# Attention with both heads of a pair in one tile: 64-row matmul pairs, values projected ahead, denominators inverted in a column

## The chip, the cores and the metric

The kernel runs on all 8 cores of one Trainium2 chip. The cores do not talk to each other: core c takes batch c // 2 and owns one half of its 1024 tokens. A core's engines are TensorE (PE in the profile, with its weight loads as PEld), VectorE (DVE), ScalarE (ACT), GpSimd (POOL) and SyncE (SP), which here only issues DMAs. The metric is the device time of the slowest core in microseconds, the median of several runs. All matrix data are float32; the type called fp32r is what one-pass matmuls read.

## What is computed

A macaron block: half a feed-forward layer, attention, half a feed-forward layer, each with a residual and behind a layer norm. The change is in the attention:

```python
qkv = x @ qkv_w + qkv_b                      # x: (4, 1024, 128), 16 heads of 64
q, k, v = ...                                # (batch, head, token, 64)
q, k = _rope(q, k, S, D)                     # rotary embedding on pairs of columns
attn = softmax(einsum('bhqd,bhkd->bhqk', q, k) / 8)
out = einsum('bhqk,bhkd->bhqd', attn, v)     # heads side by side: 1024 columns
return out @ out_w + out_b                   # x = x + this
```

The feed-forward is a mixture of 64 experts (8 chosen for each token by a sigmoid gate) plus a shared one. The kernel computes it densely, two experts at a time, first for all 1024 tokens of the batch, after the attention for the 512 that the core owns.

## The kernel before

Three stages follow each other: `ffn_stage` (1024 tokens), `attention_stage`, `ffn_stage` (512 tokens). Each engine has its own program, written out in order, and semaphores tie them together. Nothing reorders work: an instruction that waits holds up all that stand behind it on its engine.

**Precision.** A product with a float32 result is made of three one-pass matmuls: each operand is split into a high part (rounded to fp32r, a copy on ACT) and a low part (the difference, on DVE or POOL), and high x high, low x high and high x low are summed in PSUM.

**Units and steps.** The 16 heads go through in 8 units of two heads. A unit's main part is 8 steps (KB = 8), one for each block of 128 keys; the step counter g runs through all units (unit U starts at g = 8U), and all engines run `for g in range(FIRST, LAST)`. In a step PE makes the scores of 128 keys by 512 own queries for both heads (`scores`, into the two banks of `st`), ACT takes the exponential of both (`exps`, 128x1024 into a ring `p` of four), PE multiplies it with the values (`values`, into `o_ps`), and POOL adds it to the denominators (`sum_step`, seven sums a unit, `acc`). `st` has one buffer: scores of step g wait for the exponential of step g - 1, so scores and exponentials alternate.

**Ahead of the main part.** Tables fix at which step each piece of the unit to come is done. `ITEM_AT` = [-5, -3, -1, 0, 2] gives the steps of the projections: keys 0 to 511, queries, keys 512 to 1023, and the two halves of the values. A key or query item goes: `project` (PE, 3 matmuls), `raw_rows` (ACT, bias, into `t`), `swap` (SP, four DMAs that exchange rows for the rotary embedding), `rope_terms` (DVE, one product of 128x1024, two steps after), `add` (POOL, 128x512 into `r`), `high_parts` (ACT, two steps of two copies of 64x512) and `low_parts` (DVE, two subtractions of 64x512). For each head the tile `k1` holds the high part in its own 64 rows and the low part in the other 64, `k2`, `q1`, `q2` likewise, so that two matmuls of 128 rows give all three products; one spare row of `k2` and `q2` brings in the (negated) maximum. The values' items are projected, biased (ACT), transposed (PE) and copied out (ACT).

**Maxima.** Softmax's maxima come from a separate product with queries on partitions: 16 tiles of 128x512 a unit (`tile_scores` on PE, `tile_max` on DVE, in steps 2 to 6 of the unit before), then `turn_max` transposes the 128 maxima of each of four query tiles into a row (PE), and `row` copies it (ACT).

**Denominators.** `denominators` (PE, step 10 of the unit, that is step 2 of the next) multiplies `acc` with ones, so that the sum lands on 64 partitions of `d_ps`; `reciprocals` (DVE) inverts it in four pieces of 128x128, and `normalise` (DVE) multiplies. `output` (PE) projects units 0 to 5 during the last unit, and units 6 and 7 at the end; the last unit is normalised in four pieces.

The lines that matter: L703 sum, L733 low parts, L782 split of projection weights, L791 add, L833 high parts, L843 raw rows, L867 exponential, L928 rotary product, L934 maxima, L938 their negation, L947 reciprocals, L965 normalisation, L1034 maxima matmuls, L1048 turned maxima, L1062 and L1063 scores, L1074 values, L1085 denominators, L759 and L760 swap DMAs.

## Time and profile before

| | us |
|---|---|
| median of 3 runs (lowest, highest) | 583.71 (582.45, 585.92) |
| span of the profiled execution, slowest core | 581.3 |
| spans of the eight cores | 575.7 to 581.3 |
| attention, from its first instructions to its last | 183.6 to 482.4 |
| first exponential starts | 230.1 |
| last exponential ends | 473.3 |
| busy over the whole span | PE 83%, DVE 76%, POOL 65%, ACT 60% |

A row of busy time counts an instruction from its start to its end, also while it waits for a port. A matmul's end is modelled and includes a tail that overlaps the next one: back-to-back matmuls start 0.23 us apart and are shown as 0.40 long. Idle time of an engine before an instruction is put down to what released it last.

### The profile page before, as it was taken

To read this page: it belongs to the slowest core of one execution; us is meant where nothing else is said; L and a number is where in the kernel's file an instruction comes from. 1 tells how busy PE (TensorE), PEld (TensorE's weight loads), DVE (VectorE), ACT (ScalarE), POOL (GpSimd) and SP (SyncE) were. 2 spreads that over 40 slices of the span, in tenths; PEclk is the share of its full clock that TensorE was granted. 3 is DMA by queue.
4 is the path that set the end of the run, shared out by engine and by line. 5 is a ranking of instruction groups with operands and counts; after the bars stand their busy time and mean duration, and the time that the engine had idled before them with its cause. 6 is when DMAs were issued, how large, how long until landed. Compare 5 with 4: busy or idle time off the path is not lost. (4 is left out here: it accounts for less than half of the span.)

```text
span 581.3 us, 6662 instructions; the slowest of 8 cores (575.7 to 581.3 us)
## 1 busy us (share of the span) xinstructions
PE 483.1 (83%) x1954; PEld 311.5 (54%) x1954; DVE 441.6 (76%) x669; ACT 346.9 (60%) x557; POOL 377.2 (65%) x247
## 2 busy tenths in 40 slices
PE   1849999999994367898988879798887983889996
PEld 0536887777773244444544444444543541667884
DVE  4687898888876578778798989979898454876663
ACT  2734666666554375777575848577673323757773
POOL 1473999999986522677577776677578341526664
PEclk9987999999998657999899989999999995979998
DMA  5117666654512412111101010010100004069970
GB/s 168 37 33 167 180 162 172 173 149 125 130 38 57 133 33 55 32 36 33 27 15 46 19 48 22 18 36 19 30 8 0 1 1 142 29 145 254 216 150 20
DMA packets 27060, 45.87 MB, mean 79 GB/s; under 512 B 5328, under 2 KB 16592, under 8 KB 26896
## 3 DMA queue, kind: packets, MB, share of 16 engines
q1 hardware_dynamic: 27024, 45.45, 31.0%
q8 instruction: 16, 0.26, 0.2%
q14 instruction: 20, 0.16, 0.1%
HBM read 38.48 MB, written 0.66 MB: 67 GB/s over the span
## 5 line engine op out<-in xcount | busy, mean ns | idle before, releaser
L238 POOL TENSOR_TENSOR ffn_h_lo<-ffn_h,ffn_h_hi 128x512 fp32r<-128x512 f32 x91 | 130.9, 1448 | 49.8 <-ACT ffn_h_hi L302 49.7
L703 POOL TENSOR_TENSOR attn_acc<-attn_acc,attn_p 128x1024 f32<-128x1024 f32 (+1 forms) x48 | 115.3, 2401 | 10.0 <-ACT attn_p L867 5.7
L375 DVE TENSOR_TENSOR ffn_sgc<-ffn_sg,ffn_cw_wide 128x512 f32<-128x512 f32 x82 | 81.3, 991 | 35.9 <-ACT ffn_sg L311 34.6
L867 ACT ACTIVATE attn_p<-attn_st 128x1024 f32<-128x1024 f32 x64 | 65.7, 1026 | 71.2 <-PE attn_st L1063 68.5
L934 DVE TENSOR_REDUCE attn_mx<-attn_max 128x1 f32<-128x512 f32 x128 | 83.8, 686 | 26.4 <-PE attn_max L1034 25.4
L311 ACT ACTIVATE ffn_sg<-ffn_bank 128x512 f32<-128x512 f32 x99 | 59.5, 601 | 60.4 <-PE ffn_bank L459 56.1
L791 POOL TENSOR_TENSOR attn_r<-attn_t 128x512 f32<-128x512 f32 x24 | 34.0, 1417 | 70.9 <-DVE attn_t L928 70.9
L457 PE MATMUL ffn_bank<-ffn_x_hi,ffn_w_hi 128*128 128x512 f32 x192 | 76.9, 401 | 3.7 <-ACT ffn_up_sb L314 3.1
L458 PE MATMUL ffn_bank<-ffn_x_hi,w_lo 128*128 128x512 f32 x192 | 75.9, 395 | 0.0
L459 PE MATMUL ffn_bank<-ffn_x_lo,ffn_w_hi 128*128 128x512 f32 x192 | 75.3, 392 | 0.0
L1074 PE MATMUL attn_o_ps<-attn_p,attn_vp 128*64 128x512 f32 x256 | 69.9, 624 | 5.1 <-issue 5.0
L302 ACT ACTIVATE ffn_h_hi<-ffn_h 128x512 fp32r<-128x512 f32 x99 | 62.2, 629 | 16.4 <-DVE ffn_h L378 10.0
L1034 PE MATMUL attn_max<-attn_k,attn_q 128*128 128x512 f32 x128 | 51.7, 465 | 24.1 <-DVE attn_mx L934 23.9
L378 DVE TENSOR_TENSOR ffn_h<-ffn_sgc,ffn_bank 128x512 f32<-128x512 f32 x88 | 60.4, 687 | 3.0
L1034 PEld LDWEIGHTS attn_max<-attn_k,attn_q 128*128 128x128 f32 x128 | 25.9, 206 | 61.7 <-DVE attn_mx L934 31.9
L1062 PE MATMUL attn_st<-attn_q,attn_k 128*128 128x512 f32 x128 | 53.9, 421 | 2.9 <-ACT attn_q L872 2.2
L833 ACT ACTIVATE attn_k<-attn_r 64x512 fp32r<-64x512 f32 x64 | 40.3, 630 | 18.6 <-POOL attn_r L791 17.6
L1063 PE MATMUL attn_st<-attn_q,attn_k 128*128 128x512 f32 x128 | 51.1, 399 | 0.0
L733 DVE TENSOR_TENSOR attn_k<-attn_r,attn_k 64x512 fp32r<-64x512 f32 x32 | 46.3, 1446 | 0.5
L232 POOL TENSOR_TENSOR w_lo<-ffn_raw,ffn_w_hi 128x384 fp32r<-128x384 f32 x32 | 42.2, 1323 | 4.2 <-ACT ffn_w_hi L275 4.2
L457 PEld LDWEIGHTS ffn_bank<-ffn_x_hi,ffn_w_hi 128*128 128x128 f32 x192 | 36.3, 189 | 15.7 <-issue 3.9
L457 PE MATMUL ffn_bank<-ffn_h_hi,ffn_w_hi 128*128 128x512 f32 x96 | 41.7, 435 | 2.4 <-POOL ffn_h_lo L238 2.4
(158 smaller groups left out, 845.5 us busy)
## 6 DMA issues: line engine op xcount, KB each, us to landing
ffn_cw_wide<-routing SPq DMA_DIRECT2D x82, 256.0 KB, 4.4
ffn_raw<-in_w_pairs SPq DMA_DIRECT2D x64, 192.0 KB, 5.9
attn_t<-attn_t SPq DMA_DIRECT2D x96, 64.0 KB, 2.0
attn_w_raw<-in_w_attn SPq DMA_DIRECT2D x8, 192.0 KB, 2.7
attn_rope<-in_rope SPq DMA_DIRECT2D x1, 1024.0 KB, 7.0
x_sb<-in_x SPq DMA_DIRECT2D x1, 512.0 KB, 6.0
attn_wo<-in_wo SPq DMA_DIRECT2D x1, 512.0 KB, 6.5
ffn_sh_raw<-in_w_shared SPq DMA_DIRECT2D x2, 192.0 KB, 6.5
```

Source lines behind the costliest of these rows:

```text
L238: nc.gpsimd.tensor_tensor(h_lo[:, k % H_RING, :], h[:, k % H_RING, :], h_hi[:, k % H_RING, :].bitcast(F32), ALU.subtract).then_inc(lo_done, 1)
L302: nc.scalar.activation(h_hi[:, k % H_RING, :], h[:, k % H_RING, :], ACT.Copy).then_inc(hi_done, 1)
L375: nc.vector.tensor_tensor(sgc[:, b, :], sg[:, b, :], factor, ALU.mult).then_inc(t_done, 1)
L378: nc.vector.tensor_tensor(h[:, k % H_RING, :], sgc[:, b, :], up_ps[b][:], ALU.mult).then_inc(h_done, 1)
L457: nc.tensor.matmul(out, hi, mov_hi, start=first, stop=False, **kw)
L458: nc.tensor.matmul(out, lo, mov_hi, start=False, stop=False, **kw)
L459: return nc.tensor.matmul(out, hi, mov_lo, start=False, stop=last, **kw)
L703: ns.tensor_tensor(acc[:, heads, :], first, p[:, g % RING, heads, :], ALU.add).then_inc(done, 1)
L867: nc.scalar.activation(p[:, g % RING, :, :], st[:], ACT.Exp, scale=HD ** -0.5).then_inc(exp_done, 1)
L934: nc.vector.tensor_reduce(mx[:, i, qt, kh:kh + 1], max_ps[n % 2][:], AX.X, ALU.max).then_inc(max_read, 1)
L1034: nc.tensor.matmul(max_ps[n % 2][:], q1[U % 2, i][:, qt * P:(qt + 1) * P], k1[U % 2, i][:, half_cols(kh)], start=True, stop=True).then_inc ...
L1074: last = nc.tensor.matmul(o_ps[i * HD:(i + 1) * HD, :], vp[U % 2][:, kb, i * HD:(i + 1) * HD], p[:, g % RING, i, :], start=(kb == 0), stop ...
```

## The change

Only `attention_stage` and the layout of its weights change (in `ffn_stage` one semaphore is merged into another).

- **Tiles.** `k_hi`, `k_lo`, `q_hi`, `q_lo` hold both heads of a unit, head i in rows 64i to 64i + 63. A high part is one copy of 128x512 (`high_part`), a low part one subtraction of 128x512 (`low_part`).
- **Scores.** Each step has eight matmuls of 64 rows: for both heads high x high, low x high, high x low, and a product of `one_row` with `neg_row`, which brings in the maxima. The two of a pair use different row halves and write different banks of `st`.
- **Maxima.** Eight pairs a unit (`max_scores`), each two matmuls of 64 rows into a two-bank tile; `pair_max` reduces 128x2x512 to 128x2. They lie in steps 1 to 4 of the unit before. `turn_max` transposes once for both heads.
- **Values.** All values are projected before the first unit with tokens on partitions: 16 groups of 128 tokens by 512 columns, three matmuls each; DVE copies six out, ACT ten (`values_out`). Their bias no longer enters there: `value_bias` multiplies it with the output weights, and `add_bias` adds the result to the residual. No value work is left in the units.
- **Projections.** `ITEM_AT` = [-5, -4, -3]: with the lead of one unit, steps 3, 4 and 5 of the unit two before. One PSUM bank, `misc`, serves projections, turned maxima and denominators in turn.
- **Sums.** The first two exponentials of a unit are added by DVE (`first_sum`), the other six sums stay with POOL; `acc` has two buffers.
- **Denominators.** For units 0 to 6: `denominators` (PE, step 10) into `misc`, `den_copy` (ACT), `turn_den` (SP, two DMAs of one row of 512 into 128 partitions x 4), `back` (DVE, one reciprocal of 128x8), `store_back` (SP, to DRAM), `spread_back` (SP, two DMAs from DRAM to 64 partitions each), `normalise` (DVE, step 15). The last unit is done as before.

```diff
-ITEM = [("k", 0), ("q", 0), ("k", 1), ("v", 0), ("v", 1)]
-ITEM_AT = [-5, -3, -1, 0, 2]
-ROPE_AFTER, HIGH_AFTER, OTHER_AFTER = 2, 3, 4
-TILES_AT = {2: 3, 3: 3, 4: 3, 5: 3, 6: 4}
+ITEM = [("k", 0), ("q", 0), ("k", 1)]
+ITEM_AT = [-5, -4, -3]
+ROPE_AFTER, HIGH_AFTER = 2, 3
+PAIRS_AT = {1: 2, 2: 2, 3: 2, 4: 2}
+NEG_AT, FIN_AT = 5 - KB, 6 - KB
+DEN_AT, BACK_AT, NORM_AT = KB + 2, KB + 4, KB + 7
+FIRST, LAST = ITEM_AT[0] - KB, KB * UNITS + 3
+V_GROUPS, V_BANKS, V_DVE = 2 * KB, 3, 6
+BIAS_AT = FIRST + 2
...
+            def turn_den(U):
+                sp.wait_ge(den_copied, U + 1)
+                wait(sp, back_done, U)
+                for i in range(2):
+                    row = den[i * HD:i * HD + 1, :].rearrange("o (q c) -> o q c", q=P)
+                    sp.dma_start(den_col[:, i, :], row).then_inc(den_turned, 16)
+            def store_back(U):
+                sp.wait_ge(back_done, U + 1)
+                sp.dma_start(rden_dram[U].rearrange("i (q c) -> q i c", q=P), den_col[:]).then_inc(rden_stored, 16)
+            def spread_back(U):
+                sp.wait_ge(rden_stored, 16 * (U + 1))
+                wait(sp, norm_done, U)
+                for i in range(2):
+                    sp.dma_start(rden[i * HD:(i + 1) * HD, :], rden_dram[U, i].partition_broadcast(HD)).then_inc(rden_in, 16)
...
             for g in range(FIRST, LAST):
-                if is_qk(item_at(g)):
+                if item_at(g) is not None:
                     swap(*item_at(g))
                 if unit_at(g, SPLIT_AT - KB) is not None and unit_at(g, SPLIT_AT - KB) >= 2:
                     load(unit_at(g, SPLIT_AT - KB))
+                U = unit_at(g, DEN_AT + 1)
+                if U is not None and U < UNITS - 1:
+                    turn_den(U)
+                U = unit_at(g, BACK_AT + 1)
+                if U is not None and U < UNITS - 1:
+                    store_back(U)
+                U = unit_at(g, BACK_AT + 2)
+                if U is not None and U < UNITS - 1:
+                    spread_back(U)
...
+            def raw_rows(U, j):
+                q = ITEMS * U + j
+                act.wait_ge(proj_done, q + 1)
                 wait(act, add_done, q - 1)
...
+            def add_bias():
+                dve.wait_ge(const_in, 16 * 5)
+                own = x_sb[:, 0:TILES_OWN, :]
+                seq(nc.vector.tensor_tensor(own, own, out_b[:].unsqueeze(1).broadcast_to([P, TILES_OWN, P]), ALU.add))
+                dve.wait_ge(vb_done, 1)
...
+            def low_part(U, j):
+                dve.wait_ge(hi_done, q + 1)
+                nc.vector.tensor_tensor(lo[U % 2][:, cols], r[:, q % R_RING, :], hi[U % 2][:, cols].bitcast(F32),
+                                        ALU.subtract).then_inc(lo_done, 1)
+            def pair_max(U, n):
+                nc.vector.tensor_reduce(mx[:, qt, :, kh], max_ps[at % 2][:], AX.X, ALU.max).then_inc(max_read, 1)
+            def back(U):
+                dve.wait_ge(den_turned, 2 * 16 * (U + 1))
+                wait(dve, rden_stored, 16 * U)
+                nc.vector.reciprocal(den_col[:], den_col[:]).then_inc(back_done, 1)
             def normalise(U):
-                dve.wait_ge(d_read, U + 1)
+                dve.wait_ge(rden_in, 2 * 16 * (U + 1))
                 dve.wait_ge(o_copied, U + 1)
...
+                wait(pe, max_read, at - 1)
+                for i in range(2):
+                    last = nc.tensor.matmul(max_ps[at % 2][:, i, :], q_hi[U % 2][MINE[i], qt * P:(qt + 1) * P],
+                                            k_hi[U % 2][MINE[i], half_cols(kh)], start=True, stop=True)
...
                 wait(pe, exp_done, g)
-                    nc.tensor.matmul(st[:, i, :], k1[U % 2, i][:, rows], q1[U % 2, i][:], start=True, stop=False)
-                    last = nc.tensor.matmul(st[:, i, :], k2[U % 2, i][:, rows], q2[U % 2, i][:], start=False, stop=True)
+                for i in range(2):
+                    nc.tensor.matmul(st[:, i, :], k_hi[par][MINE[i], keys], q_hi[par][MINE[i], :], start=True, stop=False)
+                for i in range(2):
+                    nc.tensor.matmul(st[:, i, :], k_lo[par][MINE[i], keys], q_hi[par][MINE[i], :], start=False, stop=False)
+                for i in range(2):
+                    nc.tensor.matmul(st[:, i, :], k_hi[par][MINE[i], keys], q_lo[par][MINE[i], :], start=False, stop=False)
+                if kb == 0:
+                    pe.wait_ge(row_done, U + 1)
+                for i in range(2):
+                    last = nc.tensor.matmul(st[:, i, :], one_row[MINE[i], :], neg_row[par][MINE[i], :], start=False, stop=True)
```

DVE in a middle unit, before (`attn_max`: tiles of maxima, `attn_t`: rotary product, `attn_k` and `attn_q`: low parts):

```order
L934 TENSOR_REDUCE attn_mx<-attn_max 128x1 [waits attn_max_done] x3
L947 RECIPROCAL attn_rden<-attn_d_ps 128x128 [waits attn_norm_done,attn_den_done]
L934 TENSOR_REDUCE attn_mx<-attn_max 128x1 [waits attn_max_done] x3
L733 TENSOR_TENSOR attn_k_10<-attn_r,attn_k_10 64x512 [waits attn_hi_done]
L733 TENSOR_TENSOR attn_k_11<-attn_r,attn_k_11 64x512
L934 TENSOR_REDUCE attn_mx<-attn_max 128x1 [waits attn_max_done] x3
L928 TENSOR_TENSOR attn_t<-attn_t,attn_rope 128x1024 [waits attn_swapped0]
L934 TENSOR_REDUCE attn_mx<-attn_max 128x1 [waits attn_max_done] x3
```

and after, a whole unit from its second maxima on:

```order
L953 TENSOR_REDUCE attn_mx<-attn_max 128x2 [waits attn_max_done] x6
L975 RECIPROCAL attn_den_col<-attn_den_col 128x8 [waits attn_rden_stored,attn_den_turned]
L938 TENSOR_TENSOR attn_t<-attn_t,attn_rope 128x1024 [waits attn_swapped1]
L962 TENSOR_REDUCE attn_neg<-attn_mx 128x8 [waits attn_fin_done,attn_max_read]
L938 TENSOR_TENSOR attn_t<-attn_t,attn_rope 128x1024 [waits attn_swapped0]
L946 TENSOR_TENSOR attn_k_lo<-attn_r,attn_k_hi 128x512 [waits attn_hi_done]
L938 TENSOR_TENSOR attn_t<-attn_t,attn_rope 128x1024 [waits attn_swapped1]
L946 TENSOR_TENSOR attn_q_lo<-attn_r,attn_q_hi 128x512 [waits attn_hi_done]
L981 TENSOR_TENSOR attn_o_t<-attn_oc,attn_rden 128x512 [waits attn_o_copied,attn_rden_in]
L946 TENSOR_TENSOR attn_k_lo<-attn_r,attn_k_hi 128x512 [waits attn_hi_done]
L953 TENSOR_REDUCE attn_mx<-attn_max 128x2 [waits attn_max_done] x2
L968 TENSOR_TENSOR attn_acc<-attn_p 128x1024 [waits attn_den_done,attn_exp_done]
```

The rotary products, which were spread among the maxima, now stand together behind a reciprocal that waits for the turning DMAs, and the normalisation, which waits for the spreading DMAs, stands ahead of the last subtraction and the next unit's maxima.

SP after, the same stretch (`attn_t`: swap DMAs; before there are only these and the weights' load):

```order
L737 DMA attn_t<-attn_t 32x512
L745 DMA attn_den_col<-attn_den 128x1x4 [waits attn_den_copied]
L745 DMA attn_den_col<-attn_den 128x1x4
L736 DMA attn_t<-attn_t 32x512 [waits attn_add_done,attn_raw_done]
L737 DMA attn_t<-attn_t 32x512
L736 DMA attn_t<-attn_t 32x512
L737 DMA attn_t<-attn_t 32x512
L726 DMA attn_w_raw<-in_w_kq 128x256 [waits attn_w_split]
```

The two DMAs that turn the denominators stand between the swaps of the first and the second projection.

## Rows read from the trace of the kernel before

**Rows 1.** The page's first line.
```profile
span 581.3 us, 6662 instructions; the slowest of 8 cores (575.7 to 581.3 us)
```

**Rows 2.** Windows: length, busy (count) of PE, PEld, DVE, ACT, POOL; granted clock, DMA, GB/s; then PE alone.
```profile
183.60:230.10 46.50, 24.67 (x69) 15.31 (x70) 33.93 (x64) 23.36 (x37) 20.15 (x21) 0.63 0.31 83
239.90:433.50 193.60, 168.04 (x692) 88.95 (x691) 169.10 (x189) 132.04 (x185) 135.96 (x66) 0.97 0.12 29
...
342.00:347.00 5.00, 5.00 (x15) 0.66 0.03 9
```

**Rows 3.** Timeline of ACT (start, us): fourth exponentials of units 0, 1, 6, 7; the last.
```profile
238.86 1.03 ACT L867 ACTIVATE attn_p<-attn_st 128x1024 f32<-128x1024 f32 x1
...
268.69 1.03 ACT L867 ACTIVATE attn_p<-attn_st 128x1024 f32<-128x1024 f32 x1 [0.21 <-PE attn_st L1063]
...
432.47 1.02 ACT L867 ACTIVATE attn_p<-attn_st 128x1024 f32<-128x1024 f32 x1 [0.65 <-PE attn_st L1063]
...
460.90 1.02 ACT L867 ACTIVATE attn_p<-attn_st 128x1024 f32<-128x1024 f32 x1 [3.21 <-PE attn_st L1063]
...
472.29 1.02 ACT L867 ACTIVATE attn_p<-attn_st 128x1024 f32<-128x1024 f32 x1 [1.29 <-PE attn_st L1063]
```

**Rows 4.** Groups by line, 239.9 to 433.5 us: busy us, mean ns, idle before.
```profile
L703 POOL TENSOR_TENSOR attn_acc<-attn_acc,attn_p 128x1024 f32<-128x1024 f32 x37 | 92.8, 2509 | 3.6
L934 DVE TENSOR_REDUCE attn_mx<-attn_max 128x1 f32<-128x512 f32 x97 | 63.5, 685 | 20.0 <-PE attn_max L1034 19.4
L1074 PE MATMUL attn_o_ps<-attn_p,attn_vp 128*64 128x512 f32 x196 | 53.7, 626 | 5.0 <-issue 5.0
...
L928 DVE TENSOR_TENSOR attn_t<-attn_t,attn_rope 128x1024 f32<-128x1024 f32 x18 | 21.7, 1206 | 0.4
L947 DVE RECIPROCAL attn_rden<-attn_d_ps 128x128 f32<-128x128 f32 x21 | 20.0, 950 | 0.2
...
L703 POOL TENSOR_TENSOR attn_acc<-attn_p 128x1024 f32<-128x1024 f32 x6 | 14.3, 2391 | 5.3 <-PE attn_d_ps L1085 5.3
...
L965 DVE TENSOR_TENSOR attn_o_t<-attn_oc,attn_rden 128x512 f32<-128x512 f32 x5 | 5.0, 992 | 0.2
```

**Rows 5.** Timelines of DVE and POOL: operations alone and against each other.
```profile
200.68 1.26 POOL L791 TENSOR_TENSOR attn_r<-attn_t 128x512 f32<-128x512 f32 x1 [4.22 <-DVE attn_t L928]
203.68 1.65 POOL L791 TENSOR_TENSOR attn_r<-attn_t 128x512 f32<-128x512 f32 x1 [1.73 <-DVE attn_t L928]
216.92 1.41 DVE L733 TENSOR_TENSOR attn_k<-attn_r,attn_k 64x512 fp32r<-64x512 f32 x2
324.88 2.65 POOL L703 TENSOR_TENSOR attn_acc<-attn_acc,attn_p 128x1024 f32<-128x1024 f32 x1
325.32 2.77 DVE L733 TENSOR_TENSOR attn_q<-attn_r,attn_q 64x512 fp32r<-64x512 f32 x1
```

**Rows 6.** Timelines of PE and, last, ACT in a middle unit.
```profile
349.00 1.08 PE L1074 MATMUL attn_o_ps<-attn_p,attn_vp 128*64 128x512 f32 x4
350.01 0.72 PE L1034 MATMUL attn_max<-attn_k,attn_q 128*128 128x512 f32 x2
350.58 0.40 PE L1062 MATMUL attn_st<-attn_q,attn_k 128*128 128x512 f32 x1
350.81 0.40 PE L1063 MATMUL attn_st<-attn_q,attn_k 128*128 128x512 f32 x1
...
352.20 0.60 PE L1048 MATMUL attn_item<-ident,attn_neg 128*1 128x128 f32 x4
...
351.70 1.02 ACT L867 ACTIVATE attn_p<-attn_st 128x1024 f32<-128x1024 f32 x1 [0.55 <-PE attn_st L1063]
```

**Rows 7.** Timeline of SP, then the page's DMA issues (KB each, us to landing).
```profile
336.77 0.57 SPq L760 DMA_DIRECT2D attn_t<-attn_t  x1
...
attn_t<-attn_t SPq DMA_DIRECT2D x96, 64.0 KB, 2.0
ffn_cw_wide<-routing SPq DMA_DIRECT2D x82, 256.0 KB, 4.4
```

More of the change, by code:

```diff
@@ L673, in tiles_at @@
                 return []
-            first = sum(n for at, n in TILES_AT.items() if at < s)
-            return [(U, first + n) for n in range(TILES_AT.get(s, 0))]
+            first = sum(n for at, n in PAIRS_AT.items() if at < s)
+            return [(U, first + n) for n in range(PAIRS_AT.get(s, 0))]
         def unit_at(g, at):
@@ L984, in _ @@
+            for n in range(RECIPS):
+                last_part(n)
             dve.wait_ge(bias_done, 1)
@@ L1001, in project @@
                     pe.wait_ge(xt_evac, half + 1)
[L1003 to L1012 removed]
+                take_misc(raw_done, ITEMS * U + j + 1)
```

476 lines of the change are left out of this document (234 added, 242 removed).

## Prediction

> **What bounds the kernel now.** I read the busy time by windows first, then the spacing of the exponentials, then the groups by line, and last the timelines of VectorE (DVE), GpSimd (POOL) and the DMA queue. The stretch that changes runs from 183.6 to 482.4 us; both feed-forward stages around it keep their instructions. I mark each pair of heads ("unit") by the end of its fourth exponential and call that moment E3. E3 of the first unit is 239.9; from the second to the seventh unit there are five intervals in 432.47 − 268.69 = 163.8 us, 32.8 each; the first interval is 29.8, the last 28.4, and the four steps after the last E3 take 11.4 (472.29 + 1.02 − 461.93) [rows 3]. In the middle window no engine is full: PE 87%, DVE 87%, POOL 70%, ACT 68% [rows 2].
>
> What is full is a resource of two engines. A low-part subtraction of 64x512 alone takes 0.7 us (1.41 for two). The one that starts at 325.32, while a POOL sum runs from 324.88 to 327.53, ends at 328.09, 0.56 after the sum. The other way round, a POOL add takes 1.26 alone and 1.65 where DVE began just ahead of it [rows 5]. So a POOL operation and a DVE operation with two SBUF inputs do not run together. Reductions out of PSUM do not care: 0.685 in the mean [rows 4]. Counted at the lowest prices, a unit before holds seven POOL sums at 2.39 (16.7; the mean with waits is 2.51), three adds at 1.26 (3.8), a weight split (three quarters of an add's columns, 1.0), three rotary products at 1.21 (3.6), six subtractions at 0.7 (4.2) and a normalisation (1.0) [rows 4, 5]: 30.3 of 32.8 us.
>
> **Part by part, for a unit in the middle.**
>
> *Scores and maxima in pairs.* Four full-height matmuls of 512 columns per key block become eight of 64 rows; sixteen maxima matmuls become eight pairs. One full matmul costs 0.23 us start to start [rows 6]. Whether two of 64 rows run side by side is not in this trace; the nearest row is the value product, two matmuls that use 64 columns each: four records, 0.63 us each in the mean [rows 4], take 1.08 together [rows 6]; less a tail of 0.17 (a full matmul's 0.40 less its 0.23) each needs some 0.45, so four in a queue would take 1.8. I take a pair at 0.23 (the other end is 0.47, both in series): scores stay at 0.93 a step, the maxima fall from 3.7 to 1.9. Changing shape costs the next matmul 0.34 instead of 0.23 before its successor starts [rows 6], 0.1 for some two changes a step, as now. (The Trainium skill, "TensorEngine Tiling (Array Packing)", Key Properties, says that a change of tiling mode drains the engine. The row agrees and prices it at 0.1; by a full tail of 0.17, the excess of 0.40 over 0.23, a unit would pay about 1 us more.)
>
> *PE in sum*: scores 7.5, maxima 1.9, values 8 x 1.01 = 8.1, projection 9 x 0.23 = 2.1, the turned maxima 0.5 [rows 6], denominators 1.0, changes of shape 1.0: 22.1 per unit. Below the period, so PE does not bind if pairs run together.
>
> *Values projected first*: 48 matmuls and 16 copies out of PSUM go ahead of the loop; two value projections, their transposes and four ACT copies leave each unit. *ACT*, at 68% now, loses them and half its high-part copies and does not bind. *Subtractions* of 128x512 replace twice as many of 64x512: 3 x 0.7 saved 2.1. *Maxima on DVE*: one of 512 takes 0.685; a DVE product goes from 0.7 at 512 to 1.21 at 1024 [rows 4, 5], so I take 1.22 for a reduction of 1024 (1.37 at most): eight of them 9.8 instead of 11.0. *First sum* moves from POOL (2.38) to DVE (1.2). *Reciprocals*: four of 0.95 [rows 4] go, a tiny one of 0.2 comes.
>
> *Port total after*: six sums 14.3, three adds 3.8, split 0.9, rotary 3.6, subtractions 2.1, first sum 1.2, normalisation 1.0: 26.9. That is the floor of the period, against 30.3 now.
>
> *The new waits.* The three projections now sit in adjacent steps 3, 4, 5. The raw copy of the third waits until POOL has added the first (two halves of a ring), and it stands on ACT ahead of exponential 6; before, two steps lay between. And DVE now waits twice in order for DMAs: before `back` (the denominators turned into a column) and before `normalise` (stored to DRAM and spread back); rotary products, subtractions and maxima queue behind. SP issues one swap DMA per 0.57 to 0.6 us, landing 2.0 after its issue [rows 7]. From E3 = 0:
> raw copy of the first projection ends 1.0 (it waits for a maximum pair and a projection on PE); four swap issues to 3.4; two turning issues to 4.6, landed 6.3 (priced as a swap; a price of 4.4, that of the routing spread, would be 2.4 more [rows 7]); `back` to 6.5; rotary product to 7.8; POOL add to 9.1; raw copy of the third to 9.85 (exponential 6 was ready at 8.4, so ACT and PE lose 1.5); its swap lands 13.75; the port is in use, the third rotary product runs 14.3 to 15.4; then port work back to back: sum (17.75), subtraction (18.3), add (19.5), normalisation (20.15; its spread landed about 18.1), sum (22.5), subtraction (23.05). Only then can DVE take maxima 0 and 1 of the next unit (25.5), which frees PE for pair 3, values 9 and the denominators (27.9); scores with the handoff 1.1 to 1.2 [rows 6] and an exponential of 1.03 make E3 of the next unit 30.2.
>
> So 30.2 against 32.8. The first unit has no denominators to turn and no normalisation: the same table gives 28.4 (29.8 before). The unit before the last has no projections: steps of 2.3 to 2.6 by PE and the score-exponential pair, three with output matmuls (3.0, 3.0, 4.0 with the denominators): 22.2 (28.4 before). The last four steps and the 9.1 us after them keep their form. Sum: 28.4 + 151.0 + 22.2 = 201.6 against 222.0, −20.4.
>
> (The Trainium skill, "SBUF — State Buffer", section on the shared port pair, states the exclusion for any DVE operation with two SBUF inputs against a GpSimd operation that reads SBUF. The rotary product never met a POOL operation in this trace, so no row here shows it for that one. If rotary products were exempt, two of my waits would go, some 2 us per unit.)
>
> **The prologue.** Before, the first exponential starts at 230.1 and E3 is 239.9 [rows 2, 3]. After: 384 KB more arrives first and a broadcast of v's bias (1.0) stands before the first raw copy (+1.7); the first rotary product waits on DVE behind `add_bias`, which waits for 8 full-precision matmuls queued behind three projections and six value groups (+3.3); the third raw copy then holds ten value copies on ACT, and the high parts behind them (another +3 to +5). Against that, maxima and subtractions are cheaper and the values' in-loop work is gone (−6 or so). Walking it through gives the first exponential at about 233 and E3 at 243.9: +4.0, with −3 to +8 as bounds, since the same prices apply to queues I ordered by hand.
>
> **Total.** −20.4 + 4.0 = −16.4. The profiled execution spans 581.3 [rows 1], 2.4 below the median of 583.7; I carry the difference over: 583.7 − 16.4 = **567.3 us** (span near 565).
>
> **Rivals.**
> - *The round trips hide* and the period comes near the port's floor, 27.3: 5 x 2.9 = 14.5 and 1 of the first unit less: about 552. For it: the waits on landings are my estimate and partly lie beside port work. Against: in-order DVE.
> - *The round trips are dearer.* Pieces of 16 bytes scattered over 128 partitions have no row here. At 2.4 us more for turning, on the chain five times: 579. The same result comes if PE's idle stretches of over 2 us (18.6 to 21.3, 22.3 to 24.3 of the table) let the clock fall as it did from 342 to 347, where it was granted 0.66 behind an idle stretch, mostly the level of 1.2 GHz [rows 2].
> - *Pairs do not run together* (slower): PE then needs 40 x 0.23 = 9.3 more, 31.4, plus about 2 that it still waits: 33.5 for six units and 31 for the next, 232 against 222; the last four steps +0.9 each, prologue +4: 601. It decides from a pair of about 0.43 us, where PE's sum passes 30.2.
> - *The change does not do what it says*: value work only moves. It does move, but the port never carried it, so nothing hangs on that.
>
> **Chances.** Forecast (560 to 574) 0.47; hidden round trips 0.23; dearer ones or cold clock (574 to 586) 0.18; serial pairs or another slowdown 0.12. The range leaves out the last and a little of the second: 548 to 586. A measurement tells about 0.5% (2.9 us) from no change: faster 0.79, same 0.08, slower 0.13.
>
> **What the profile would show.** The eight score matmuls of a step in 0.9 to 1.0 us, two starts together; E3 to E3 of 30; POOL sums of 2.4 to 3.4 and subtractions of up to 2.8 by the port; DVE idle before `back` until 6 us after E3, and little idle before `normalise`; exponential 6 late by 1 to 2 us behind the raw copy; no projection unit near 22. Wrong if PE is busy throughout (serial pairs), if DVE idles at `normalise` for more than 2 us (DMA dearer), or if the period nears 27 (my waits overlap).

## The result and the profile after

| | before | after |
|---|---|---|
| time, median (lowest to highest), us | 583.71 (582.45 to 585.92) | 594.94 (590.98 to 605.38) |
| ratio after/before, 95% interval | | 1.0163 [1.0124, 1.0203] |
| span of the profiled execution, us | 581.3 | 589.2 |
| E3 of unit 0 | 239.9 | 244.6 |
| first interval / mean of the five in the middle / last | 29.8 / 32.8 / 28.4 | 30.5 / 33.9 / 23.3 |
| last four steps, us | 11.4 | 12.0 |
| granted clock over the five intervals | 0.97 | 0.86 |

The change costs 1.6%; 567.3 was forecast, with 548 to 586 as its range. Executions in which the cores of one die took longer at a lower granted clock are left out of every ratio, and one run further down (e6_no_dma_warm) has too few others to give one. Of the 7.9 us by which the span grew, 4.7 lie before E3 of unit 0, 0.7 in the first interval, 5.9 in the five middle ones (169.7 against 163.8), 0.6 in the last four steps and 1.1 behind them; the interval of the unit without projections gives 5.1 back. The timeline of ACT, where E3 of two middle units is read (342.82 and 376.7, against [rows 3]):

```profile
341.79 1.03 ACT L859 ACTIVATE attn_p<-attn_st 128x1024 f32<-128x1024 f32 x1 [0.63 <-PE attn_st L1120]
...
375.69 1.03 ACT L859 ACTIVATE attn_p<-attn_st 128x1024 f32<-128x1024 f32 x1 [0.82 <-PE attn_st L1120]
```

Windows: the five middle intervals before, the same after, then the end of the first interval after and two stretches of the unit shown below (columns as in [rows 2]).

```profile
269.70:433.50 163.80, 141.06 (x577) 74.39 (x576) 145.30 (x161) 110.03 (x155) 113.92 (x56) 0.97 0.11 28
...
275.10:444.80 169.70, 132.82 (x648) 57.10 (x646) 116.40 (x91) 68.86 (x89) 104.65 (x49) 0.86 0.14 34
...
265.00:275.10 10.10, 8.90 (x35) 3.84 (x35) 7.97 (x7) 2.87 (x4) 5.92 (x3) 0.66 0.00 0
363.90:368.70 4.80, 0.86 (x10) 0.35 (x6) 4.80 (x4) 1.02 (x1) 2.91 (x2) 0.57 0.00 0
368.70:376.70 8.00, 7.66 (x27) 3.11 (x27) 5.24 (x5) 1.61 (x2) 2.35 (x1) 0.62 0.01 2
```

Every engine is busy for less time than before (PE for 132.8 us against 141.1, DVE for 116.4 against 145.3), and none is full: PE 78%, DVE 69%, POOL 62%, ACT 41%. So the time went into waits. One of them is seen in each unit: in the 4.8 us up to 368.7 DVE is busy throughout and PE does 0.86 us of work. In the 8 us behind it PE is busy, at a granted clock of 0.62, that is mostly the lower level of 1.2 GHz.

Groups by line, 275.1 to 444.8 us (busy us, mean ns, idle before), which answer to [rows 4]:

```profile
L708 POOL TENSOR_TENSOR attn_acc<-attn_acc,attn_p 128x1024 f32<-128x1024 f32 x30 | 79.1, 2638 | 37.2 <-DVE attn_acc L968 20.5 <-ACT attn_p L859 16.0
L953 DVE TENSOR_REDUCE attn_mx<-attn_max 128x2 f32<-128x1024 f32 x41 | 48.2, 1216 | 21.4 <-PE attn_max L1088 21.4
L938 DVE TENSOR_TENSOR attn_t<-attn_t,attn_rope 128x1024 f32<-128x1024 f32 x15 | 24.7, 1646 | 11.2 <-DMA attn_t<-attn_t 11.2
L946 DVE TENSOR_TENSOR attn_k_lo<-attn_r,attn_k_hi 128x512 fp32r<-128x512 f32 x10 | 19.8, 1984 | 8.2 <-ACT attn_k_hi L836 8.2
L981 DVE TENSOR_TENSOR attn_o_t<-attn_oc,attn_rden 128x512 f32<-128x512 f32 x5 | 12.0, 2392 | 8.0 <-DMA attn_rden<-softmax_sums 8.0
```

The maxima cost what was forecast (1.22). The subtraction for the keys (0.7 alone), the rotary product (1.21 alone) and the normalisation (0.99 before [rows 4]) take 1.98, 1.65 and 2.39 in the mean: they often wait for a GpSimd operation at the shared port. Before each normalisation DVE is idle for 1.6 us more, waiting for the spread.

The middle unit from 342.82, first DVE, then POOL (timelines; start, us):

```profile
354.45 1.16 DVE L946 TENSOR_TENSOR attn_k_lo<-attn_r,attn_k_hi 128x512 fp32r<-128x512 f32 x1 [1.62 <-ACT attn_k_hi L836]
356.98 3.18 DVE L938 TENSOR_TENSOR attn_t<-attn_t,attn_rope 128x1024 f32<-128x1024 f32 x1 [1.37 <-DMA attn_t<-attn_t]
360.09 0.68 DVE L946 TENSOR_TENSOR attn_q_lo<-attn_r,attn_q_hi 128x512 fp32r<-128x512 f32 x1
362.30 2.46 DVE L981 TENSOR_TENSOR attn_o_t<-attn_oc,attn_rden 128x512 f32<-128x512 f32 x1 [1.53 <-DMA attn_rden<-softmax_sums]
364.68 2.83 DVE L946 TENSOR_TENSOR attn_k_lo<-attn_r,attn_k_hi 128x512 fp32r<-128x512 f32 x1
367.43 2.34 DVE L953 TENSOR_REDUCE attn_mx<-attn_max 128x2 f32<-128x1024 f32 x2
```

```profile
356.71 2.37 POOL L708 TENSOR_TENSOR attn_acc<-attn_acc,attn_p 128x1024 f32<-128x1024 f32 x1
360.25 1.65 POOL L788 TENSOR_TENSOR attn_r<-attn_t 128x512 f32<-128x512 f32 x1 [1.16 <-DVE attn_t L938]
361.86 5.10 POOL L708 TENSOR_TENSOR attn_acc<-attn_acc,attn_p 128x1024 f32<-128x1024 f32 x2
```

The third rotary product starts 0.27 us behind a sum and ends 1.08 after it. The normalisation starts 0.44 behind a sum and lasts 2.46, and the subtraction behind it waits out the second of those two sums.

PE behind it:

```profile
368.69 0.80 PE L1088 MATMUL attn_max<-attn_k_hi,attn_q_hi 64*128 64x512 f32 x2 [3.94 <-DVE attn_mx L953]
369.83 0.79 PE L1088 MATMUL attn_max<-attn_k_hi,attn_q_hi 64*128 64x512 f32 x2 [0.34 <-DVE attn_mx L953]
370.55 1.97 PE L1130 MATMUL attn_o_ps<-attn_p,attn_vp 128*64 128x512 f32 x4
372.31 1.92 PE L1141 MATMUL attn_misc<-attn_acc,attn_ones 128*64 128x512 f32 x4
374.16 0.79 PE L1112 MATMUL attn_st<-attn_q_hi,attn_k_hi 64*128 64x512 f32 x2
```

PE was idle for 3.94 us; after that the values take 1.97 instead of 1.08 [rows 6], and the denominators 1.92, where run e4 below, at the full clock, shows 1.03. All five middle units have the long form (1.90 to 1.92). Before, such a hole lay ahead of the window from 342 to 347, where the granted clock was 0.66 [rows 2]:

```profile
341.74 0.47 PE L1034 MATMUL attn_max<-attn_k,attn_q 128*128 128x512 f32 x1 [2.98 <-DVE attn_mx L934]
```

SyncE's timeline in the same unit, then the page's DMA issues (KB each, us to landing), which answer to [rows 7]:

```profile
352.52 0.51 SPq L736 DMA_DIRECT2D attn_t<-attn_t  x1
...
354.34 0.59 SPq L737 DMA_DIRECT2D attn_t<-attn_t  x1
354.97 0.58 SPq L750 DMA_DIRECT2D softmax_sums<-attn_den_col  x1
358.87 1.12 SPq L757 DMA_DIRECT2D attn_rden<-softmax_sums  x2
...
attn_den_col<-attn_den SPq DMA_DIRECT2D x14, 2.0 KB, 2.0
softmax_sums<-attn_den_col SPq DMA_DIRECT2D x7, 4.0 KB, 3.2
```

The tiny reciprocals were ready at 349.25 (0.20 us from 349.05). Their store went out 5.7 us later, behind the four swaps of the third item.

### The profile page after: what moved, and what is told of

It is laid out like the page before. It is cut to its first block and busy times, and to the rows that moved or that the text cites. A ratio compares the mean times of both kernels' runs of the same rounds, so it can differ in the third digit from the quotient of the medians.

```text
span 589.2 us, 6799 instructions; the slowest of 8 cores (580.3 to 589.2 us)
## 1 busy us (share of the span) xinstructions
PE 480.3 (82%) x2130; PEld 295.4 (50%) x2130; DVE 399.7 (68%) x566; ACT 287.5 (49%) x464; POOL 355.4 (60%) x232
## 5 line engine op out<-in xcount | busy, mean ns | idle before, releaser
L708 POOL TENSOR_TENSOR attn_acc<-attn_acc,attn_p 128x1024 f32<-128x1024 f32 (+1 forms) x48 | 119.6, 2491 | 61.8 <-ACT attn_p L859 33.9
L953 DVE TENSOR_REDUCE attn_mx<-attn_max 128x2 f32<-128x1024 f32 x64 | 74.9, 1216 | 25.1 <-PE attn_max L1088 25.1
L1130 PE MATMUL attn_o_ps<-attn_p,attn_vp 128*64 128x512 f32 x256 | 74.7, 664 | 0.1
L302 ACT ACTIVATE ffn_h_hi<-ffn_h 128x512 fp32r<-128x512 f32 x99 | 62.3, 630 | 16.4 <-DVE ffn_h L378 10.0
L788 POOL TENSOR_TENSOR attn_r<-attn_t 128x512 f32<-128x512 f32 x24 | 37.4, 1558 | 42.6 <-DVE attn_t L938 42.6
L938 DVE TENSOR_TENSOR attn_t<-attn_t,attn_rope 128x1024 f32<-128x1024 f32 x24 | 38.3, 1599 | 18.3 <-DMA attn_t<-attn_t 18.3
L1088 PE MATMUL attn_max<-attn_k_hi,attn_q_hi 64*128 64x512 f32 x128 | 28.2, 493 | 27.0 <-DVE attn_mx L953 27.0
L1112 PEld LDWEIGHTS attn_st<-attn_q_hi,attn_k_hi 64*128 64x128 f32 x128 | 12.7, 192 | 71.9 <-ACT attn_p L859 39.4
L1112 PE MATMUL attn_st<-attn_q_hi,attn_k_hi 64*128 64x512 f32 x128 | 33.6, 520 | 14.6 <-ACT attn_p L859 13.7
L459 PEld LDWEIGHTS ffn_bank<-ffn_x_lo,ffn_w_hi 128*128 128x128 f32 x192 | 36.5, 190 | 8.6
L458 PEld LDWEIGHTS ffn_bank<-ffn_x_hi,w_lo 128*128 128x128 f32 x192 | 36.1, 188 | 7.7
```

The costliest lines, as they stand in the source:

```text
L302: nc.scalar.activation(h_hi[:, k % H_RING, :], h[:, k % H_RING, :], ACT.Copy).then_inc(hi_done, 1)
L458: nc.tensor.matmul(out, lo, mov_hi, start=False, stop=False, **kw)
L459: return nc.tensor.matmul(out, hi, mov_lo, start=False, stop=last, **kw)
L708: ns.tensor_tensor(total, total, p[:, g % RING, heads, :], ALU.add).then_inc(done, 1)
L953: nc.vector.tensor_reduce(mx[:, qt, :, kh], max_ps[at % 2][:], AX.X, ALU.max).then_inc(max_read, 1)
L1130: last = nc.tensor.matmul(o_ps[i * HD:(i + 1) * HD, :], vp[:, kb, at:at + HD], p[:, g % RING, i, :], start=(kb == 0), stop=(kb == KB - 1))
```

## Experiments

Theory: three things lengthen the unit, in a chain. The trips by DMA hold the normalisation back until it meets a GpSimd sum at the shared port; the port's collisions push the maxima out; PE idles for them and runs at the lower clock afterwards. The rivals are that PE or its clock alone sets the period, or the DMAs' latency alone. "Span" and "middle" (mean of the five intervals between E3 of units 1 and 6; clock and all) are from the profiled execution, the ratio is to the kernel before, timed beside it. "Behind" is the time from the end of the last exponential to the end of the span, most of it the feed-forward stage, which no edit touches.

| run | ratio, 95% | span | E3(0) | middle | clock | behind |
|---|---|---|---|---|---|---|
| before | 1 | 581.3 | 239.9 | 32.8 | 0.97 | 108.0 |
| after | 1.0163 [1.0124, 1.0203] | 589.2 | 244.6 | 33.9 | 0.86 | 109.1 |
| e1_norm_late | 0.9932 [0.9906, 0.9958] | 577.0 | 248.2 | 31.4 | 0.90 | 105.5 |
| e2_no_dma | 0.9908 [0.9872, 0.9943] | 573.7 | 246.0 | 30.7 | 0.89 | 108.0 |
| e3_items_apart | 0.9998 [0.9972, 1.0024] | 582.7 | 241.7 | 32.7 | 0.90 | 111.0 |
| e4_warm | 1.0125 [1.0084, 1.0167] | 588.9 | 247.9 | 32.0 | 0.96 | 114.2 |
| e5_no_dma_apart | 0.9945 [0.9914, 0.9975] | 579.7 | 240.5 | 31.9 | 0.89 | 113.0 |
| e6_no_dma_warm | none | 565.7 | 247.1 | 29.3 | 0.97 | 108.9 |
| e7_half_sums | 0.9779 [0.9744, 0.9813] | 569.2 | 244.8 | 30.3 | 0.90 | 111.7 |
| e8_all_three | 0.9947 [0.9916, 0.9977] | 579.4 | 241.4 | 31.5 | 0.93 | 113.8 |
| e9_no_dma_warm_1 | 0.9778 [0.9752, 0.9803] | 567.1 | 243.6 | 29.3 | 0.97 | 111.8 |
| e10_late_warm_1 | 0.9877 [0.9849, 0.9905] | 572.1 | 246.1 | 30.2 | 0.95 | 109.5 |
| e11_half_no_dma | 0.9393 [0.9376, 0.9411] | 545.5 | 247.0 | 25.7 | 1.00 | 109.0 |
| e12_store_first | 0.9985 [0.9956, 1.0014] | 582.1 | 245.3 | 31.3 | 0.90 | 114.6 |
| e13_store_first_warm | 0.9844 [0.9787, 0.9901] | 574.5 | 245.1 | 30.0 | 0.95 | 114.0 |

Behind the last exponential the profiled cores differ by up to 9 us, so runs are compared by the middle units first. With the store issued first (e12), for one, the stage ran at 0.80, PE doing the same work as in after at 0.88:

```profile
480.10:589.20 109.10, 86.72 (x346) 63.97 (x346) 67.60 (x145) 61.77 (x116) 49.94 (x39) 0.88 0.58 127
...
467.50:582.10 114.60, 93.81 (x346) 71.13 (x346) 67.60 (x145) 61.65 (x117) 49.89 (x39) 0.80 0.57 121
```

In e4 it took 114.2 at 0.90, so the clock isn't the only reason. Why the stage differs is open.

**The normalisation later.** For units 0 to 5 it is issued on DVE at step 20 instead of 15, so that nothing queues behind the spread.

```
-                U = unit_at(g, NORM_AT)
-                if U is not None and U < UNITS - 1:
+                U = unit_at(g, NORM_LATE)          # KB + 12
+                if U is not None and U < UNITS - 2:
                     normalise(U)
+                if unit_at(g, NORM_AT) == UNITS - 2:
+                    normalise(UNITS - 2)
```

> Edit: the normalisation of units 0 to 5 moves on DVE from step 15 to step 20 of its unit, behind the next unit's maxima; all else as changed. In the changed kernel a middle unit takes 33.9 us from fourth exponential to fourth exponential, and two things stand between the last sum and the next scores: DVE's normalisation, which waits for its DMA and then 2.4 us for the port, and PE's clock, which falls during the idle stretch of 4 us that follows from it. Theory A (the in-order wait at normalise delays the last subtraction and the next maxima, and the idle stretch costs the clock): both go, 4 to 5 us a unit, period 29 to 30, total 594.9 - 5 x 4.5 = 572. Theory B (only the clock matters, and it falls anyway): the period drops by at most the 2.5 us of the normalisation, total 582. Theory C (the port is full, whatever the order): period stays at 33 to 34, total 590 to 595.

Measured: 2.5 us less per unit, 0.9932, a median of 579.2. The wait is a real cause, but not A's 4 to 5 us. The gain is the most that B allowed (2.5), and as B says the clock still falls: PE still idles before the maxima and the values still take 1.97.

**No trips.** Four reciprocals of 128 columns on DVE from ACT's copy take the place of turning, storing and spreading. Two lines of the edit:

```
-                nc.vector.reciprocal(den_col[:], den_col[:]).then_inc(back_done, 1)
...
+                last = nc.vector.reciprocal(rden[:, cols], den[:, cols])   # one piece in each of 4 steps
```

> Edit: the route of the denominators through DMAs and DRAM is taken out. ACT's copy stays; DVE inverts its 128x512 in four pieces of 128x128 in steps 4 to 7, 0.95 us each, into the tile that the normalisation reads, which stays at step 15. Theory A (the round trip is what delays DVE): DVE gains two waits (some 1.2 and 1.9 us) and the swaps of the second projection start 1.2 us earlier, but it pays 3.6 us of reciprocals where it was idle; period about 31, total near 580. Theory B (DMAs lie beside port work and cost nothing): period 33 to 35, total 592 to 600, as the reciprocals only add.

Measured: 30.7 us a unit, 0.9908, with 3.8 us more of reciprocals on DVE. A holds, B falls. The old way of inverting is better here than the new one, in the new kernel too.

**Items apart.** `ITEM_AT = [-5, -4, -3]` becomes `[-5, -3, -1]`.

> Edit: ITEM_AT goes from [-5, -4, -3] to [-5, -3, -1], the spacing of the keys and queries before the change. Theory A (adjacent projections make the third raw copy wait on ACT and make PE and exponential 6 late by 1.2 us, and crowd three rotary products and their adds into the time of the sums): period 31 to 32, total near 582. Theory B (the wait at normalise sets the period alone, whatever comes before): period 33.5 to 34, total 592 to 595.

Measured: between the two theories, 32.7. The port collisions only change place: the second rotary product takes 3.39 us, the query's subtraction 2.85 in the mean, and the spread is still waited for (2.20 in the unit looked at). With the trips gone as well (e5, below) the distance is a loss in the middle units.

**Idle matmuls.** Sixteen matmuls that nobody reads, on PE where it stands before the third pair of maxima.

```
+                if g > 0 and g % KB == 2 and pairs_at(g):
+                    pe.wait_ge(*misc_reads[-1])
+                    for n in range(16):
+                        nc.tensor.matmul(misc[:], x_hi[:, 0:P], x_hi[:, 0:BANK], start=True, stop=True)
```

> Edit: 16 matmuls of 512 columns without use (3.7 us at full clock) are put on PE between the scores of step 2 and the maxima that wait for DVE, where PE is idle for 4 to 5 us in the changed kernel. They leave out nothing and add only to a bank that the denominators overwrite. Theory A (the idle stretch lowers the clock to 1.2 GHz, and the maxima, values, denominators and scores behind it then take 6.2 us instead of 3.9): the period falls by about 2.3 us in six or seven intervals, total 594.9 - 14 = 581. Theory B (the clock is not on the chain): no gain, total 595 to 600.

PE's timeline of that run:

```profile
364.44 5.53 PE L1164 MATMUL attn_misc<-attn_x_hi 128*128 128x512 f32 x16
369.90 0.73 PE L1088 MATMUL attn_max<-attn_k_hi,attn_q_hi 64*128 64x512 f32 x4
370.57 1.08 PE L1130 MATMUL attn_o_ps<-attn_p,attn_vp 128*64 128x512 f32 x4
371.48 1.03 PE L1141 MATMUL attn_misc<-attn_acc,attn_ones 128*64 128x512 f32 x4
```

and ACT's, the exponential that ends this unit:

```profile
373.68 1.03 ACT L859 ACTIVATE attn_p<-attn_st 128x1024 f32<-128x1024 f32 x1 [0.53 <-PE attn_st L1120]
```

Extra work on the idle engine shortens the unit by 1.9 us: values 1.08, denominators 1.03. The sixteen took 5.53 us where A counted 3.7, so they began at the lower clock themselves, and the maxima behind them start at 369.90 instead of 368.69. From the start of the values to E3 it is now 4.1 us (370.57 to 374.71), against 6.2 in after (370.55 to 376.72). A's 2.3 us a unit nearly holds, its 581 us doesn't: the median is 591.1 and the ratio falls only from 1.0163 to 1.0125. In the profiled execution the five units gain 9.6 us, but E3 of unit 0 comes 3.3 us later, the first interval is 0.9 longer and the time behind the last exponential 5.1.

**Two and three edits together**, without DMA: e5 is e2 with the items apart, e6 is e2 with eight idle matmuls in each unit, e8 is all three.

> The changed kernel with two of the earlier edits together: the denominators inverted on VectorE (four pieces, no DMA) and the projected items begun 5, 3 and 1 steps ahead of their unit. Theory A (the trips by DMA and the crowd around the last item each cost time, and both end in the same wait, the maxima that come late): the gains overlap. Without DMA alone the middle units took 30.8 us, with the items apart alone 32.7 against 33.9, so together 29.5 to 31, and the time is 572 to 580. Theory B (they are separate costs and add up): 33.9 - 3.1 - 1.2 = 29.6 in each unit, 570. Theory C (items further apart only move the collision to the wait at the scores' low parts): 31.5 to 32.5, 582 to 588.

> The changed kernel with the denominators inverted on VectorE (no DMA), and eight idle matmuls (extra work whose result nobody reads) on TensorE in the gap ahead of the unit's third pair of scores. In the run without DMA alone, TensorE stood for 1.7 and 0.3 us before the values at 1.97 us and the denominators at 1.90, which take 1.08 and 1.03 at the full clock. Theory A (the fallen clock is a cost of its own, about 1.8 to 2.3 us in a unit, whatever the trips cost): middle units 28.8 to 29.5 in place of 30.8, the time 568 to 572. Theory B (the time that the low clock costs is slack here, since VectorE's maxima end the unit): 30.5 to 31, 578 to 580. Theory C (the idle matmuls start at the low clock themselves and are in the way): over 31.5, over 583.

> The changed kernel with all three edits: no DMA for the denominators, items 5, 3 and 1 steps ahead, eight idle matmuls in the gap. Theory A (each takes away a part of the wait at the unit's maxima): middle units 28 to 29.5, the time 563 to 572, below the kernel before. Theory B (what is left after the removal of the DMA is VectorE's and GpSimd's shared port, which none of the other two edits shortens; 27 us of it in a unit): no shorter than with no DMA alone, 30 to 31, 575 to 580.

The items apart lose with the trips gone (31.9 against 30.7): the rotary product then takes 2.35 us in the mean (15 of them, 35.3 us) against 1.99. That is C of e5 by the unit. Eight idle matmuls gain 1.4 us a unit (30.7 to 29.3), as A of e6 said. The three together (31.5) are 2.2 longer than the two without the items apart, which fits neither theory's 28 to 31.

**Half of GpSimd's sums.** In units 0 to 6 GpSimd sums only one head, so this kernel leaves out most of the other head's denominators and doesn't compute the reference. VectorE, ScalarE and TensorE keep all their work.

```
-   sum_step(pool, nc.gpsimd, slice(1 if sums_shared(g - 1) else 0, 2), acc_done, g - 1)
+   sum_step(pool, nc.gpsimd, slice(1 if sums_shared(g - 1) else 0, 2 if sums_shared(g - 1) else 1), acc_done, g - 1)
```

> The changed kernel with GpSimd's sums of the exponentials cut to one head's half in units 0 to 6 (the other head's denominators are left out of the computation): six sums of 512 columns in a unit in place of 1024, some 1.2 us in place of 2.4 each when alone. Nothing of it is on TensorE, ScalarE or VectorE. Theory A (the exclusion of VectorE's two-input operations and GpSimd's operations stretches the rotary product, the low parts and the normalisation): the rotary product of the last item takes 1.2 to 2.0 us in place of 3.2, the normalisation under 1.3 in place of 2.4, the maxima come 3 to 5 us earlier, and the middle units take 29 to 30.5, the time 565 to 575. Theory B (TensorE's own work and clock set the period, and the exclusion is hidden behind it): 33.5 to 34 in each unit, 592 to 597. Theory C (the DMA chain alone sets it: normalisation waits for the spread at 19.5): the unit falls by at most 1 us, 588 or more.

Timeline of DVE in that run, a middle unit:

```profile
345.53 1.62 DVE L938 TENSOR_TENSOR attn_t<-attn_t,attn_rope 128x1024 f32<-128x1024 f32 x1 [0.59 <-DMA attn_t<-attn_t]
347.08 0.68 DVE L946 TENSOR_TENSOR attn_q_lo<-attn_r,attn_q_hi 128x512 fp32r<-128x512 f32 x1
350.52 1.60 DVE L981 TENSOR_TENSOR attn_o_t<-attn_oc,attn_rden 128x512 f32<-128x512 f32 x1 [2.76 <-DMA attn_rden<-softmax_sums]
352.04 0.68 DVE L946 TENSOR_TENSOR attn_k_lo<-attn_r,attn_k_hi 128x512 fp32r<-128x512 f32 x1
```

VectorE's own operations shrink though only GpSimd's were cut: in this unit the third rotary product from 3.18 to 1.62, the normalisation from 2.46 to 1.60, the subtraction from 2.83 to 0.68; in the mean of the middle units the rotary products from 1.65 to 1.30, the normalisation from 2.39 to 1.04, the keys' subtraction from 1.98 to 1.10. The unit falls by 3.6 us. Theory A holds, B and C fall. The normalisation now waits 2.76 us for its spread.

**Both large causes out.** The halved sums of e7 (with what they leave out) and e2's reciprocals without trips.

> The changed kernel with GpSimd's sums halved (the second head's denominators left out of the computation in units 0 to 6) and the denominators inverted on VectorE without DMA, both at once. Each alone brought the middle units from 33.9 to 30.4 and 30.7. Theory A (both act on one wait, the maxima behind the low part of the last item, so what is left when both are gone is TensorE's work of 22 us, the scores' exponentials and a cold stretch of 1 to 2 us): 27.5 to 29, the time 555 to 565. Theory B (TensorE's own work and the clock bound the unit by 30.5, whatever is taken from the other engines): 30 to 30.7, 570 to 575. Theory C (fully additive, 33.9 - 3.5 - 3.2): 27.2, 550 to 555.

Windows over the five middle intervals of this run (answers to after's five intervals), and PE where after had its hole:

```profile
272.70:401.20 128.50, 119.32 (x648) 53.48 (x646) 115.29 (x106) 68.22 (x90) 67.55 (x49) 1.00 0.14 35
```

```profile
344.09 0.50 PE L1084 MATMUL attn_max<-attn_k_hi,attn_q_hi 64*128 64x512 f32 x2 [0.60 <-DVE attn_mx L944]
345.22 0.51 PE L1084 MATMUL attn_max<-attn_k_hi,attn_q_hi 64*128 64x512 f32 x2 [0.63 <-DVE attn_mx L944]
345.66 1.08 PE L1126 MATMUL attn_o_ps<-attn_p,attn_vp 128*64 128x512 f32 x4
346.57 1.03 PE L1137 MATMUL attn_misc<-attn_acc,attn_ones 128*64 128x512 f32 x4
```

25.7 us, below all three theories' figures. The two gains (3.6 and 3.2) should add up to 6.8; they give 8.2. The rest goes along with the clock: each edit alone leaves PE an idle stretch with the lowered clock behind it (0.90 and 0.89 over the middle), both together leave 0.60 and 0.63 us, and the full clock stays (1.00). PE is then busy for 93%, so it is probably the next bound.

**SyncE's order.** In the step behind the reciprocals the store is issued ahead of the third item's swaps.

```
             for g in range(FIRST, LAST):
+                U = unit_at(g, BACK_AT + 1)
+                if U is not None and U < UNITS - 1:
+                    store_back(U)
                 if item_at(g) is not None:
                     swap(*item_at(g))
...
-                U = unit_at(g, BACK_AT + 1)
-                if U is not None and U < UNITS - 1:
-                    store_back(U)
```

> The changed kernel with one edit in SyncE's order: in the step after the reciprocals, the store of them to DRAM is issued ahead of the four swaps of the third item, and not behind them and the weight load. In the changed kernel the reciprocals ended at 349.24 us, but their store was issued at 354.97, when the swaps (352.52 to 354.9, held by a late raw copy) were out; the spread was issued at 358.87 and landed at 362.30, where the normalisation began. Theory A (SyncE's queue order, not the time a DMA takes, makes the normalisation late): the store goes out at 349.3 to 350, the spread's two issues from 354.9, landed by 359, before the normalisation's turn at 360.8. VectorE no longer idles there (1.53 us before); the unit falls from 33.9 to 31.5 to 32.5, the time to 580 to 586. Theory B (the store's own 3.4 us and the spread's 3.2 set it, and the order costs nothing): 33.5 to 34, 592 or more. Theory C (the normalisation that now comes earlier meets a GpSimd sum, and the exclusion takes the gain back): VectorE's idle gone but the unit over 33.

SyncE's timeline of that run, then DVE's:

```profile
347.51 0.46 SPq L750 DMA_DIRECT2D softmax_sums<-attn_den_col  x1
349.25 0.51 SPq L736 DMA_DIRECT2D attn_t<-attn_t  x1
...
351.80 1.15 SPq L757 DMA_DIRECT2D attn_rden<-softmax_sums  x2
```

```profile
354.58 2.87 DVE L946 TENSOR_TENSOR attn_q_lo<-attn_r,attn_q_hi 128x512 fp32r<-128x512 f32 x1
357.37 1.75 DVE L981 TENSOR_TENSOR attn_o_t<-attn_oc,attn_rden 128x512 f32<-128x512 f32 x1
359.27 2.62 DVE L946 TENSOR_TENSOR attn_k_lo<-attn_r,attn_k_hi 128x512 fp32r<-128x512 f32 x1
```

The store leaves before the swaps, and DVE has no idle time ahead of the normalisation. The unit takes 31.3, 2.6 less; moving the normalisation late gave 2.5, dropping the trips 3.2 (with the reciprocals that came in their place). So the order of three lines was most of the price of the trips; the latency of the store and the spread was not the limit by itself (theory A). The normalisation still pays 1.1 us at the port (1.75 against 0.65 alone). The ratio shows less of it, 0.9985, no difference from the kernel before: of the 12.9 us gained in the five units, 5.5 are lost again in the profiled execution behind the last exponential.

**The combinations.** e9 is e2 with eight idle matmuls from unit 1 on, e10 is e1 with the same, e13 is e12 with the same:

> The changed kernel with the denominators inverted on VectorE (no DMA) and the eight idle matmuls in the gap, these now from unit 1 on only. With them in unit 0 too, its fourth exponential ended at 247.1 us against 246.0 without, and the middle units took 29.3 against 30.7. Theory A (the idle matmuls pay only where TensorE stands): unit 0's fourth exponential at 246.0, the middle units at 28.7 to 29.7, so the time 566 to 570, that is 2.2 to 3% below the kernel before. Theory B (the gain in the one profile was that profile's core, and the granted clock varies by itself): middle units 30 to 31, the time 574 to 580.

> The changed kernel with its trips by DMA left as they are, the normalisation moved from step 15 to step 20 (as in the first run), and the eight idle matmuls from unit 1 on. Theory A (the trips cost only through the normalisation that waits for them in front of the maxima, and the rest of the loss is the clock): the middle units, 31.4 with the late normalisation alone, fall by 1.4 to 2.0 to 29.4 to 30, the time 567 to 572, as without any DMA. Theory B (the DMA trips have a second cost, SyncE's queue and the swaps that stand behind them): 31 to 31.5, the time 577 or more.

> The same edit of SyncE's order, and eight idle matmuls on TensorE in the gap from unit 1 on. With the normalisation moved late in place of the earlier store, the idle matmuls brought the middle units from 31.4 to 30.2 and the time to 574.9. Theory A (order and clock are the two causes that the DMA trips bring in): 30 to 31 a unit, 571 to 576, below the kernel before with the change itself left whole. Theory B (the earlier store only moves the wait): 32 to 33, 583 or more.

In all three the idle matmuls bring 1.2 to 1.4 us a unit. A holds for e9 and, by the unit (30.0), for e13; e10 reached 574.9 where 567 to 572 was expected, its unit 30.2 where 29.4 to 30. The eight don't always run at the full clock. In e6 they took 2.11, 3.57, 2.10, 3.32 and 3.29 us in the five middle units, and the intervals they lie in are 28.7, 29.6, 28.7, 29.6 and 29.6; in e10 3.52, 3.62, 3.47, 3.30 and 2.11, with 29.9, 30.8, 30.6, 30.5 and 29.1. So a unit in which part of them ran at the lower clock is longer, by 0.9 us in e6 and 0.8 to 1.7 in e10, and e10 has four of these, e6 three. What decides it is open. e9, at 569.3 us and 2.2% below the kernel before, is the fastest with a ratio that computes the reference. In e13 the change with its trips kept, one issue moved and eight useless matmuls, is 1.6% faster than before (1.0 to 2.1).

## Why the prediction was wrong

The profiled span was to be 581.3 − 16.4 = 564.9 and is 589.2. The 24.3 us divide so:

| term | forecast | measured | miss |
|---|---|---|---|
| five middle intervals | 151.0 | 169.7 | +18.7 |
| first interval | 28.4 | 30.5 | +2.1 |
| unit without projections | 22.2 | 23.3 | +1.1 |
| last four steps and what follows | +0 | +1.7 | +1.7 |
| start, E3(0) | 243.9 | 244.6 | +0.7 |

- **Pairs of 64-row matmuls at 0.23 us: right.** Two starts lie together, and the four forms of the scores start at 344.04, 344.38, 344.62 and 344.85. The serial rival is out.
- **Start +4.0: right in size** (+4.7), though no run separates its terms. Maxima at 1.22: right (1.216). The turning of the denominators: right (2.0 to land, reciprocal at 6.2 to 6.4 behind E3, 6.5 forecast).
- **The middle unit's timetable: right as far as 9.7 us, wrong behind it; this term failed.** The entry "the third rotary product runs 14.3 to 15.4" took the port to be free from 14.3 on. The product started at 14.16 and ended at 17.3, as a sum had just begun. This delay alone cost nothing yet: the normalisation began at 19.5, as in the table, since the spread landed then (forecast 18.1) and the table had port work up to there. But it was priced as 0.65 behind "add (19.5)" with the next sum behind it; GpSimd began that sum right behind its add, at 19.04, and it came first, with a second sum ahead of the subtraction. The normalisation ended at 21.9 (20.15), the subtraction at 24.7 (23.05), the maxima at 26.95 (25.5): +1.45.
- **The clock: a rival that I priced, but not in the forecast.** From the maxima to the next E3 the table had 4.7 us (25.5 to 30.2); it took 6.95, from 26.95 to 33.9: +2.25. The clock accounts for 2.0 of it (6.2 against 4.1 from the values to E3, e4). Together 3.7 in each of five units. My own table showed PE idle from 18.6 to 21.3 and from 22.3 to 24.3; before, PE had run from 342 to 347 at a clock of 0.66 [rows 2], behind an idle stretch of 2.98 us. The sum went by the full clock all the same, so the clock was put at nothing there. That rival (579) took either dearer trips or the clock; the clock came, the trips were late by their order, and the port's 1.45 came on top. The first interval (+2.1) has no normalisation and no trips; there the granted clock is 0.66 in the last 10 us, and with half of GpSimd's sums it takes 25.8 in place of 30.5; with the idle matmuls in that unit too (e6) it takes 28.1 in place of 30.8 (e2). Port and clock lengthen it without any trip.
- **The trips: placed without a margin.** The forecast priced the turning as a swap (2.0) and names no price for the store or the spread; each took 3.2 us to land in the median. The spread landed at 19.5, not 18.1. I had SyncE's order in the table but treated it as given; e12 shows that it is worth 2.6 us a unit (DVE idles 1.6 for it, and the normalisation then meets a sum).
- **The port's floor of 26.9: not reached** with the order as it is. e11, with 7 us less on the port and no trips, ran at 25.7.
- The unit without projections and the last four steps measure 23.3 and 12.0 in every run above but before, whatever was changed, so port, trips and clock don't explain their misses; what does is open.
- The direction failed through the 3.7 us a unit: 5 x 3.7 = 18.5 us is more than the whole gain forecast (16.4). The median (594.94, of all five executions) lies 3.4 us further above the span than before's (5.7 against 2.4); the profiled execution, at 590.98, is the fastest of the five, and its trace can't explain that part.
- None of the three signs of being wrong came: PE wasn't busy throughout, DVE's wait at `normalise` (1.6) stayed under 2 us, and the period wasn't near 27. They covered the rivals and not the collision that decided.

Still open: how e7's gain divides between the exclusion at the port and GpSimd's shorter queue of work. The lengths of VectorE's operations show the first; the second can't be excluded, as fewer columns make both shorter.

The Trainium skill ("SBUF — State Buffer", section "Who interferes with whom") states the exclusion for a VectorE instruction with two SBUF inputs against a GpSimd instruction that reads SBUF. The trace agrees for the one that no row before had shown: a rotary product of 3.18 us against a sum, 1.21 alone.

## What to carry to other kernels

If two engines exclude each other at a port, give the sum of their work as a floor only, and price each operation of the critical chain once more as if it met the longest operation of the other engine: here it was 1.5 us a unit. When the forecast's own timetable leaves TensorE idle, and the trace of before shows a lowered clock behind a hole of about that length, put the slower matmuls behind it in the sum, not among the rivals. And when a result makes a round trip by DMA, look first at what its issue stands behind in the queue: moving three lines gave 2.6 us a unit, removing the trips 3.2.

## What the runs showed that I had not expected

- Useless matmuls made the kernel faster: eight in each unit, 30.7 to 29.3 us, and the granted clock 0.89 to 0.97.
- Two cures gave more together than the sum of both (8.2 against 6.8 us). Of the three runs, only the one with both leaves PE no hole above 0.63 us at the maxima, and only there does the clock stay at 1.00.
- A store of 128 partitions x 2 x 16 bytes to DRAM (4 KB) took 3.2 us to land, longer than a swap of 64 KB inside SBUF (2.0).
